# Splitting the last output tile into 384 and 128 columns in place of 256 and 256

**Trace summary.** How to read it: one execution, slowest core, us unless ns; L and a number is a source line. 1 busy time by engine, 2 the same in 40 slices (tenths; PEclk the granted TensorE clock), 3 DMA queues, 4 the chain that set the end, 5 groups by cost and what they waited for, 6 DMA issues and landing times.

```text
span 101.4 us, 1985 instructions; the slowest of 8 cores (100.1 to 101.4 us)
## 1 busy us (share of the span) xinstructions
PE 95.3 (94%) x666; PEld 77.5 (76%) x666; DVE 43.5 (43%) x98; ACT 42.5 (42%) x80; POOL 14.9 (15%) x43
## 2 busy tenths in 40 slices
PE   5999999999999999999999999999999999999910
PEld 5978888888888988888888898888888855856800
DVE  1063799045544981037300168223650067506470
ACT  2542253688766202227222430222742242855750
POOL 3000002000001409100000002800000003713720
PEclk9999999999999999999999999999999999999995
DMA  0598999698946400110020000020001300234263
GB/s 4 174 254 271 332 321 300 229 290 252 350 149 244 183 0 0 40 65 6 2 85 19 0 6 0 2 80 23 0 0 29 82 0 0 98 112 157 95 240 135
DMA packets 7930, 11.74 MB, mean 116 GB/s; under 512 B 1904, under 2 KB 2672, under 8 KB 7920
## 3 DMA queue, kind: packets, MB, share of 16 engines
q1 hardware_dynamic: 7488, 11.23, 35.1%
q10 hardware_dynamic: 432, 0.39, 1.2%
HBM read 9.50 MB, written 2.11 MB: 115 GB/s over the span
## 4 chain that ended last, share of the span: by engine, by line
PE 94%; DVE 1%; POOLq 1%; issue 1%; DVEq 0%
PE ring L462 22%; PE ring L380 22%; PE ring L363 11%; PE ring L399 9%; PE gram L514 8%; PE gram L380 5%; PE gram L374 4%; PE aux L380 3%; PE spare_bank L380 3%; PE ring L428 3%; PE ring L487 1%; PE gram L487 1%; PE gram L370 1%; PE gram L475 1%; PE aux L487 1%; PE aux L502 1%
## 5 line engine op out<-in xcount | busy, mean ns | idle before, releaser
L561 ACT ACTIVATE zT<-ring 128x512 f32<-128x512 f32 x12 | 7.2, 598 | 17.7 <-PE ring L380 15.5
L462 PE MATMUL ring<-w_hi,hT_hi 128*128 128x512 f32 (+1 forms) x36 | 13.4, 372 | 0.0
L462 PE MATMUL ring<-w_lo,hT_hi 128*128 128x512 f32 (+1 forms) x36 | 13.2, 366 | 0.0
L462 PE MATMUL ring<-w_hi,hT_lo 128*128 128x512 f32 (+1 forms) x36 | 13.2, 365 | 0.0
L380 PE MATMUL ring<-hT_hi,w_hi 128*128 128x512 f32 x32 | 12.6, 392 | 0.0
L725 DVE TENSOR_TENSOR w_lo<-stage,w_hi 128x512 fp32r<-128x512 f32 x16 | 10.7, 704 | 4.3 <-ACT w_hi L553 4.3
L380 PE MATMUL ring<-hT_hi,w_lo 128*128 128x512 f32 x32 | 12.5, 389 | 0.0
L380 PE MATMUL ring<-hT_lo,w_hi 128*128 128x512 f32 x32 | 12.5, 389 | 0.0
L462 PEld LDWEIGHTS ring<-w_hi,hT_hi 128*128 128x128 f32 x36 | 6.8, 188 | 2.7 <-issue 1.6
L721 DVE TENSOR_TENSOR w_lo<-ring,w_hi 128x512 fp32r<-128x512 f32 x4 | 2.8, 692 | 14.1 <-ACT w_hi L561 14.1
L561 ACT ACTIVATE stage<-ring 128x512 f32<-128x512 f32 (+1 forms) x8 | 4.5, 568 | 8.7 <-PE ring L462 8.7
(11 more groups left out here) (132 smaller groups left out, 160.8 us busy)
## 6 DMA issues: line engine op xcount, KB each, us to landing
stage<-x SPq DMA_DIRECT2D x2, 1024.0 KB, 10.2
stage<-xT SPq DMA_DIRECT2D x7, 256.0 KB, 9.6
out<-stage SPq DMA_DIRECT2D x7, 256.0 KB, 2.3
stage<-wT_grav SPq DMA_DIRECT2D x4, 256.0 KB, 8.8
stage<-w_v SPq DMA_DIRECT2D x4, 256.0 KB, 5.4
stage<-wT_o SPq DMA_DIRECT2D x4, 256.0 KB, 7.8
stage<-wT_lang SPq DMA_DIRECT2D x3, 256.0 KB, 8.3
spread<-cols_dram SPq DMA_DIRECT2D x4, 128.0 KB, 2.8
```

The lines of the kernel that those rows point to most:

```text
L462: last = pe.matmul(bank(name), a[g][:, c, tile], b[:, c, cols_], start=(c == 0 and n == 0), stop=(c == DC - 1 and n == 2))
L561: act.activation(dst, bank(name), ACT.Copy).then_inc(hi_written, 1)
```

**Timings so far.**

| what | value |
|---|---|
| device time, median of 3 (lowest, highest) | 103.76 us (103.59, 105.03) |
| span of the profiled execution, slowest core | 101.4 us |
| device time of the profiled execution | not recorded by itself; it is an execution of the same kernel, of which the times above are three |
| PE busy | 95.3 us, 94% of the span |
| DVE, ACT, POOL busy | 43.5, 42.5, 14.9 us |
| chain that ended last | PE 94%, DVE 1% |
| 92.30 to 95.40 us of the span | PE busy 3.10 of 3.10 us, granted clock 1.00 |
| 95.40 to 96.70 us | PE 1.24 of 1.30 us |
| 96.70 to 99.00 us | PE 0.00, DVE 1.70, ACT 1.16 of 2.30 us |
| issue to landing of the last stores | 2.0 us (ScalarE's), 2.2 us (SyncE's), 128 KB each |

**Reference program.**

```python
def reference(x, adj, W_lang, W_grav, W_V, W_O, gate_logit, log_sigma):
    z_l, z_g, v = x @ W_lang.T, x @ W_grav.T, x @ W_V.T
    zn  = z_l / maximum(norm(z_l), EPS)
    A_l = maximum(zn @ zn.T, 0) * not_eye
    d2  = maximum(sq(z_g) + sq(z_g).T - 2 * z_g @ z_g.T, 0)
    A_g = exp(-d2 / (2 * sigma**2)) * not_eye          # sigma = exp(log_sigma)
    K   = w_l * row_stochastic(A_l * adj) + (1 - w_l) * row_stochastic(A_g * adj)
    return layernorm(x + (K @ v) @ W_O.T)
```

**Modification.** The last tile's parts have 384 and 128 columns; the lists of columns, the PSUM banks, the statistics, the normalisation and the stores of the two parts follow. Part 1's values are copied by one ACTIVATE in place of two, and part 1's output is made by the ordinary out_job, with one pair of matmuls in place of two pairs.

```diff
@@ -26,7 +26,8 @@
     LATE = GROUPS * TILES - 2
     HALVES = (slice(0, HALF), slice(HALF, D))
     BATCHES = ((0, 1), (1, 1), (2, 2), (4, 1), (5, 1), (6, 1))
-    LAST_PIECES = (slice(0, P), slice(P, HALF))
+    CUT = D - P
+    LAST_PARTS = (slice(0, CUT), slice(CUT, D))
     RING = 4
     assert P == 2 * N and ROWS == D == 512 and GROUPS == 2 and DC == TILES
 
@@ -66,13 +67,13 @@
                 ("out", 0, 0): gram_banks[0], ("out", 0, 1): spare_bank[:, :],
                 ("out", 0, 2): aux[:, :], ("out", 0, 3): gram_banks[1],
                 ("out", 1, 0): ring[3][:, :], ("out", 1, 1): ring[0][:, :], ("out", 1, 2): gram_banks[0],
-                ("out", 1, 3, 0): spare_bank[:, 0:HALF], ("out", 1, 3, 1): aux[:, 0:HALF]}
+                ("out", 1, 3, 0): spare_bank[:, 0:CUT], ("out", 1, 3, 1): aux[:, 0:D - CUT]}
         ring_jobs = [name for name in order if name not in BANK and name[:3] != ("v", *LAST)]
         for i, name in enumerate(ring_jobs):
             BANK[name] = ring[i % RING][:, :]
         BEFORE_IN_BANK = dict(zip(ring_jobs[RING:], ring_jobs))
         for half, name in enumerate((("v", 1, 1), ("v", 1, 2))):
-            BANK["v", *LAST, half] = BANK[name][:, 0:HALF]
+            BANK["v", *LAST, half] = BANK[name][:, 0:(CUT, D - CUT)[half]]
             BEFORE_IN_BANK["v", *LAST, half] = name
 
         stage = [sb(f"stage{i}", [P, DC, D]) for i in range(4)]
@@ -118,7 +119,6 @@
         factor_spread = sb("factor_spread", [P, N, TILES, 2])
         kT_own = [sb(f"kT_own{g}", [P, TILES, N]) for g in range(GROUPS)]
         v_full = [stage[0], stage[1]]
-        last_v = v_full[LAST[0]][:, LAST[1], HALVES[1]]
 
         spread_by_tile = spread[:, :, :, :].rearrange("p m t w -> p t w m")
 
@@ -187,7 +187,7 @@
 
         def columns_of(name):
 
-            return slice(name[3] * HALF, (name[3] + 1) * HALF) if len(name) == 4 else slice(0, D)
+            return LAST_PARTS[name[3]] if len(name) == 4 else slice(0, D)
 
         def own(a, graph, *index):
 
@@ -276,7 +276,7 @@
                     sp.dma_start(out_rows[g, t], rows[g][:, t, :]).then_inc(out_stored, 16)
             g, t = LAST
             sp.wait_ge(last_ready[1], 1)
-            sp.dma_start(out_rows[g, t][:, HALVES[1]], rows[g][:, t, HALVES[1]]).then_inc(out_stored, 16)
+            sp.dma_start(out_rows[g, t][:, LAST_PARTS[1]], rows[g][:, t, LAST_PARTS[1]]).then_inc(out_stored, 16)
             sp.wait_ge(out_stored, 16 * (GROUPS * TILES + 1))
 
         @block.gpsimd
@@ -489,20 +489,6 @@
                                          start=False, stop=True, skip_group_check=True)
                     last.then_inc(ring_filled, 1)
 
-            def last_out_job():
-
-                name = ("out", *LAST, 1)
-                g, t = LAST
-                pe.wait_ge(kT_ready, g + 1)
-                pe.wait_ge(seeded, SEED_COUNT[name])
-                for i, piece in enumerate(LAST_PIECES):
-                    pe.wait_ge(hi_written, HI_COUNT["v", *LAST, 1] + i)
-                    for a in range(2):
-                        rows_a = slice(a * N, (a + 1) * N)
-                        last = pe.matmul(bank(name)[rows_a, piece], kT_own[g][rows_a, t, :], last_v[rows_a, piece],
-                                         start=False, stop=True, skip_group_check=True)
-                last.then_inc(ring_filled, 1)
-
             def grams(g):
 
                 pe.wait_ge(hi_written, HI_COUNT["z", g, GRAV, DC - 1])
@@ -542,7 +528,7 @@
             v_job(("v", 1, 3, 0))
             v_job(("v", 1, 3, 1))
             out_job(("out", 1, 3, 0))
-            last_out_job()
+            out_job(("out", 1, 3, 1))
 
         @block.scalar
         def _(act):
@@ -568,12 +554,6 @@
 
             def v_part(name):
                 hi(name, v_full[name[1]][:, name[2], columns_of(name)])
-
-            def last_v_pieces():
-                name = ("v", *LAST, 1)
-                act.wait_ge(ring_filled, JOB[name] + 1)
-                for piece in LAST_PIECES:
-                    act.activation(last_v[:, piece], bank(name)[:, piece], ACT.Copy).then_inc(hi_written, 1)
 
             def exps(g):
                 act.wait_ge(cols_ready, g * 3 + 3)
@@ -614,12 +594,12 @@
             def scale_first_half():
                 g, t = LAST
                 i = g * TILES + t
-                half = rows[g][:, t, HALVES[0]]
+                half = rows[g][:, t, LAST_PARTS[0]]
                 act.wait_ge(centred_ready, 1)
                 act.wait_ge(rstd_ready, i + 1)
                 act.activation(half, half, ACT.Copy, scale=rstd[:, i:i + 1]).then_inc(last_ready[0], 1)
                 act.wait_ge(last_ready[0], 1)
-                act.dma_start(out_rows[g, t][:, HALVES[0]], half).then_inc(out_stored, 16)
+                act.dma_start(out_rows[g, t][:, LAST_PARTS[0]], half).then_inc(out_stored, 16)
 
             def normalise(g, t):
                 i = g * TILES + t
@@ -692,7 +672,7 @@
             seed_behind_output(("out", 1, 3, 1), 2)
             v_part(("v", 1, 3, 0))
             normalise(1, 0)
-            last_v_pieces()
+            v_part(("v", 1, 3, 1))
             normalise(1, 1)
             normalise(1, 2)
             scale_first_half()
@@ -829,7 +809,7 @@
                 g, t = LAST
                 i = g * TILES + t
                 dve.wait_ge(moments_ready, i + 1)
-                dve.tensor_scalar(rows[g][:, t, HALVES[0]], bank(("out", g, t, 0)), moments[:, i, 0:1], None,
+                dve.tensor_scalar(rows[g][:, t, LAST_PARTS[0]], bank(("out", g, t, 0)), moments[:, i, 0:1], None,
                                   ALU.subtract).then_inc(centred_ready, 1)
 
             def normalise_second_half():
@@ -837,7 +817,7 @@
                 g, t = LAST
                 i = g * TILES + t
                 dve.wait_ge(rstd_ready, i + 1)
-                dve.tensor_scalar(rows[g][:, t, HALVES[1]], bank(("out", g, t, 1)), moments[:, i, 0:1], rstd[:, i:i + 1],
+                dve.tensor_scalar(rows[g][:, t, LAST_PARTS[1]], bank(("out", g, t, 1)), moments[:, i, 0:1], rstd[:, i:i + 1],
                                   ALU.subtract, ALU.mult).then_inc(last_ready[1], 1)
 
             def empty_parts():
```

**Forecast.** The prediction took TensorE to bound the kernel, through the last tile's 24 value matmuls. Their stream at +1.6 us and the tail at +0.1 us summed to +1.7 us, giving 105.4 us, range 103.7 to 106.1.

**After the run.** New time over old: 1.0042, so close to no change.

| | before | after |
|---|---|---|
| device time, median of 20 runs | 103.27 us | 103.70 us |
| lowest, highest | 102.94, 105.16 | 103.18, 105.41 |
| ratio to before, 95% interval | | 1.0042, 1.0024 to 1.0061 |
| span of the profiled execution, slowest core | 101.4 us | 102.6 us (its device time 104.17) |

The change costs 0.4%, some 0.43 us (0.0042 x 103.27). It is slower, as was forecast, but by far less: the forecast was 105.4 us.

The account below looks back on a forecast made before the run.

Parts of the forecast that it names:

- TensorE and the last 24 value matmuls bound the end: Chain of waits runs almost wholly through TensorE; the last tile's 24 value matmuls hold it for 3.07 us.
- Twelve matmuls of 384 columns take 2.18 us: Last tile's wide value matmuls: about 0.18 us each, twelve 2.18 us, against 1.54 us for twelve of 256 columns.
- the slower streaming of the other number type: Last tile's narrow value matmuls: 128 columns priced from four-byte matmuls, about 0.21 us each, twelve 2.5 us; likelier than not.
- the forecast 1.6: Last tile's 24 value matmuls: the stream grows from 3.07 to about 4.7 us, +1.6.
- The strongest way to the other side: Narrow value matmuls stream at the wide ones' rate; stream keeps 3.07 us, shorter last part about pays for first: 103.8 us.
- The narrow part's savings are given back by the longer first part: Behind the stream: one copy and shorter last statistics save about 0.3 us; first statistics, 0.43 to about 0.57, take most back.
- the tail is +0.1 us: Work behind the value matmuls, copy, statistics, scaling and store together: +0.1 us.
- ScalarE's scaling grows to about 0.63 us and its store lands last: First part's scaling grows from 0.51 us to about 0.63; its store holds 192 KB instead of 128, likely landing last.

**Why the prediction was right about the direction and wrong about the size.**

**Main cause.** The change costs 0.4% because the twelve value matmuls that were narrowed hardly got shorter. Each loads 128 columns of weights and then streams its moving operand. With 256 moving columns they follow each other at 0.120 us and with 128 still at 0.112: the next weights must be loaded, the loads are 0.11 us apart in the trace, and a narrower moving operand doesn't shorten them. Twelve matmuls grew from 0.120 to 0.176 us (+0.67) as their columns went from 256 to 384, and the other twelve gave back only 0.14. The chain of waits runs through TensorE up to these 24 matmuls, and they hold it for 3.59 us in place of 3.07. With five of the narrow matmuls left out, so that the stream was 3.02 us and all else as after the change, the kernel took 1.0006 of before (0.9981 to 1.0030) in place of 1.0042 (1.0024 to 1.0061). The two intervals just overlap; the traces are clearer, with 6.58 and 7.10 us from the first of the value matmuls to the last scaling, and 6.48 before. With 320 and 192 columns the stream was 3.28 us, the work behind it shorter, the last scaling at 6.57 us, and the time 0.9996 (0.9970 to 1.0021).

Point by point:

- *TensorE and the last 24 value matmuls bound the end.* Right: they are in the chain before and after, and their growth of 0.52 us is most of the 0.62 us by which the end of the kernel grew in the trace.
- *Twelve matmuls of 384 columns take 2.18 us.* Right within 0.1: they were 0.176 us apart, 2.1 us in all.
- *Twelve of 128 columns fall to the slower streaming of the other number type, 0.21 us each, 2.5 us in all.* This is the step that failed: they took 0.112 us each, at most 1.34 in all, so the stream grew by 0.52 us and not by the forecast 1.6. No row had a one-pass matmul that narrow, and the price was taken from a matmul of another type. With 64 columns of weights in place of 128 the same narrow matmuls followed each other at 0.060 us, and with all 128 the first two did so too, so 128 columns stream at the wide ones' rate or near it (0.42 ns a column would be 0.054).
- *The strongest way to the other side: 128 columns cost in proportion, 0.07 us, the stream keeps its 3.07 us, and the time is 103.8 us.* The rate was right and the stream was not, as it grew by 0.52 us. A slope between 256 and 512 columns was drawn on to 128, past the point where the weight load takes over. Its time of 103.8 lies near the measured 103.7, but started from a median of 103.76 for before, where 20 runs gave 103.27: the rival forecast no change, and there was one. That the measured time meets the stated range at its lower end, 103.7, is luck of the same kind. The stated 105.4 (its terms make 105.5) was 1.7 us above the measured time: 0.5 from the start, 1.2 from the change.
- *The narrow part's savings are given back by the longer first part, since VectorE becomes the one that is waited for; the tail is +0.1 us.* Right. The copy of part 1's values fell from 0.45 to 0.28 us and its statistics from 0.43 to 0.28, but the statistics of part 0 grew from 0.43 to 0.56 us and those of part 1 waited for them. From the stream's end to the last scaling it is 3.51 us against 3.41, so +0.10 in the trace.
- *ScalarE's scaling grows to about 0.63 us and its store lands last.* Right: 0.62 us, issued 0.26 us behind the 64 KB store on seven of the eight cores, and it landed later on the same seven (on the eighth both were issued together and SyncE's landed 0.2 us later). The larger store cost nothing on most cores: counted from the first of the value matmuls, the last landing came 0.39 us later than before (median of the eight cores), and the last scaling 0.6.

A warning was to be had from the trace of before: the stationary operand of each of these matmuls has 128 columns, each has a weight load of its own, and the loads were recorded as busy in 2.94 of the 3.10 us around the stream.

The Trainium skill, page "TensorE: Matmul & The Clock Gate", section "LDWEIGHTS (loading the stationary operand)", gives a load's time as its columns divided by 1.2, in ns, whatever the rows. An estimate from it is 107 ns for 128 columns and 53 ns for 64. This case's traces agree for 128 columns, 112 ns between matmuls. For 64 the 60 ns between matmuls only say that a load takes no longer, as 128 moving columns streamed in 60 ns with 128 columns of weights too. The same page, section "Back-to-back issue gap", says that both the load and the matmul set the distance in a stream, which the traces bear out, and has 81 ns for 128 columns, where 112 were measured here with this number type; the measurement decides.

**What to carry to other kernels.**

Price a narrow matmul by the larger of two times, that of its moving columns and that of its weight load, and look for the width at which the second takes over before cutting a tile: here between 192 and 256 moving columns for 128 columns of weights. An uneven cut takes columns from a matmul that gets no shorter below that width and gives them to one that pays for each. Of the three cuts measured here the equal halves had the shortest stream, 3.07 us against 3.28 (320 and 192) and 3.59 (384 and 128); a short last piece pays only if what it saves behind the stream is more than the columns it pushes into the long one, and only while the engine that takes the long piece is done before the short one arrives.

**What the runs showed of the hardware that was not expected.**

- Distance between value matmuls of this number type at a granted clock of 1.00: 0.176 us for 384 moving columns, 0.147 for 320, 0.120 for 256, 0.112 for 192 and 0.112 for 128, all with 128 columns of weights; 0.060 us for 128 moving columns with 64 columns of weights. The first two narrow ones of a stream are closer, 0.06 us at 128 moving columns and 0.09 at 192, though each has 128 columns of weights. The records' own lengths hide this: 276 ns for 128 columns and 283 for 256.
- In the kernel before, the plain float32 products of each graph with itself (64 columns of weights, 64 moving) write the two halves of the 128 partitions in turn. They left 128 records in 3.95 us, 0.031 us apart, each with a load record of its own. So loads of 64 columns can follow each other faster than the 0.060 us above; no run here changed what lets them.
- The last store of 192 KB took 1.9 to 2.3 us from issue to landing on seven cores and 3.0 on one, in the kernel after and likewise where part 1's values were made of seven products; 128 KB took 2.0 to 2.3 us in the kernel before. On the two late cores SyncE's issue of the 64 KB just ahead was long too, 0.76 and 0.71 us against 0.33 to 0.38. With 64 columns of weights, also a 192 KB store, no core took over 2.4 us. Why single cores were late isn't settled.
